# A selective scan whose direct pairs are fewer and spread, with state and output copies moved to other engines

**Trace summary.** One profiled execution on the slowest core, in us unless ns is written; L12 is line 12 of the kernel. 1 busy time (PEld: TensorE's weight loads), 2 busy tenths in 40 slices (PEclk: granted clock), 3 DMA queues, 4 the chain that ended last, 5 costly groups with the idle time before them and its releaser, 6 DMA issues. The chain is left out here.

```text
span 3124.2 us, 42536 instructions; the slowest of 8 cores (3110.1 to 3124.2 us)
## 1 busy us (share of the span) xinstructions
PE 2389.8 (76%) x13873; PEld 1219.7 (39%) x13873; DVE 2504.4 (80%) x2821; ACT 2249.8 (72%) x4231; POOL 2007.8 (64%) x937
## 2 busy tenths in 40 slices
PE   7666767767776676777776666776999999977776
PEld 3222222222222222222222222343699999943323
DVE  6669999999999999989999997675566666568883
ACT  2278877878888787877878775366476766659993
POOL 3279999988999899999999987000455555400001
PEclk9878887887888777777788887998999999989998
DMA  5053534435444353544435342002444444100000
GB/s 201 38 131 88 126 100 100 123 79 124 102 109 115 88 132 84 123 102 105 118 94 124 87 103 71 18 1 63 105 86 86 86 86 86 35 13 1 1 1 7
DMA packets 145021, 260.56 MB, mean 83 GB/s; under 512 B 22664, under 2 KB 81688, under 8 KB 143264
## 3 DMA queue, kind: packets, MB, share of 16 engines
q1 hardware_dynamic: 144800, 257.85, 34.3%
HBM read 112.40 MB, written 11.14 MB: 40 GB/s over the span
## 5 line engine op out<-in xcount | busy, mean ns | idle before, releaser
L1062 POOL TENSOR_TENSOR h<-h,c_rep 128x1024 f32<-128x1024 f32 x512 | 1197.8, 2364 | 121.5 <-ACT state L900 121.4
L721 PE MATMUL ps_inflow<-common_sb,ub_tok 128*128 128x128 f32 x2048 | 382.1, 330 | 285.4 <-DVE h L1032 284.5
L738 PE MATMUL ps_y<-h,common_sb 128*32 128x512 f32 x2048 | 589.5, 752 | 8.7 <-POOL h L1062 8.6
L1032 DVE TENSOR_TENSOR_SCAN h<-da_sb,state,ps_inflow 128x512 f32<-128x512 f32 x448 | 546.1, 1259 | 51.1 <-ACT da_sb L941 30.6
L1032 DVE TENSOR_TENSOR_SCAN h<-ps_da,state,h 128x512 f32<-128x512 f32 x448 | 547.1, 1262 | 39.9 <-issue 35.0
L645 POOL TENSOR_TENSOR h<-xt,b_rep 128x1024 f32<-128x1024 f32 x160 | 458.4, 2865 | 72.8 <-DMA xt<-poly 68.3
L721 PEld LDWEIGHTS ps_inflow<-common_sb,ub_tok 128*128 128x128 f32 x2048 | 268.7, 166 | 589.3 <-DVE h L1032 306.2
L2049 DVE TENSOR_TENSOR z_lo<-s_ps_z,z_hi 128x512 fp32r<-128x512 f32 x512 | 318.0, 683 | 196.0 <-ACT z_hi L2020 196.0
L889 ACT ACTIVATE ub_tok<-u_rows,b_tok 128x256 f32<-128x256 f32 x1024 | 452.9, 497 | 3.9 <-ACT u_rows L851 0.4
L2020 ACT ACTIVATE z_hi<-s_ps_z 128x512 fp32r<-128x512 f32 x512 | 265.1, 606 | 156.5 <-PE s_ps_z L1965 156.5
L900 ACT ACTIVATE state<-h 128x2 f32<-128x2 f32 x512 | 102.4, 200 | 343.6 <-DVE h L1032 342.5
(11 more groups left out here) (354 smaller groups left out, 4029.7 us busy)
## 6 DMA issues: line engine op xcount, KB each, us to landing
d_rep<-delta SPq DMA_DIRECT2D x512, 128.0 KB, 3.1
xt<-poly SPq DMA_DIRECT2D x512, 128.0 KB, 3.0
c_rep<-staged_bc SPq DMA_DIRECT2D x128, 256.0 KB
phi_in<-phi_table SPq DMA_DIRECT2D x128, 256.0 KB, 5.1
b_rep<-staged_bc SPq DMA_DIRECT2D x64, 256.0 KB
x_in<-x_rows SPq DMA_DIRECT2D x128, 64.0 KB, 4.8
xt<-in_x_cm_dram SPq DMA_DIRECT2D x8, 512.0 KB, 7.5
m_plus<-in_m_plus_dram SPq DMA_DIRECT2D x4, 1024.0 KB, 5.1
```

The lines of the kernel that those rows point to most:

```text
L721: mm = pe.transpose(ps_r[f][:, i * P:(i + 1) * P], ub[hf][:, i, f * QUADS + q, :], identity)
L738: pe.matmul(ps_y[part * DB:(part + 1) * DB, f, :], cm("sum4"), h[x % HR][:, f, :], start=False, stop=(n >= PAIRS - KINDS * QUADS + KINDS * ...
L1032: dve.tensor_tensor_scan(h[x % HR][:, f, order], da[v % RING][:, order], inflow, start, ALU.mult, ALU.add).then_inc(scanned, 1)
L1062: pool.tensor_tensor(h[x % HR][:, :, :], h[x % HR][:, :, :], halves(c_rep[:, g, :], 2), ALU.mult).then_inc(hc_ready, 1)
```

**Timings so far.**

| | before |
|---|---|
| time, median of 3 (range) | 3127.07 us (3123.05 to 3136.3) |
| time of the profiled execution, its span | 3126.02 us, 3124.2 us |
| busy over the span: PE, DVE, ACT, POOL | 2389.8, 2504.4, 2249.8, 2007.8 us |
| HBM read, written | 112.40 MB, 11.14 MB |
| granted TensorE clock, mean of the slowest core | 0.862 |

**Task.**

```python
xc = silu(conv3x3_depthwise(xi) + conv_b)            # 256 channels, 4096 places
xs = [xc by rows, xc by columns, and both reversed]   # 4 directions k
dts, Bs, Cs = split(x_proj_w[k] @ xs[k])              # 8, 16, 16 rows
delta = softplus(dt_w[k] @ dts + dt_b[k])
h[d, n] = exp(delta[d] * A[d, n]) * h[d, n] + delta[d] * x[d] * B[n]   # along the places
y[d]   = sum_n h[d, n] * C[n] + D[d] * x[d]           # summed over the 4 directions
```

**Modification.**

- Three groups of four pairs are turned (12 pairs a step, three buffers `ub`), and the four direct ones are those with n = 0, 4, 8, 12. All of these are scaled by GpSimd, into two buffers of their own (`direct`), not into `h`.
- The decay of turned pairs goes to four SBUF buffers, that of direct ones to PSUM (`ps_even`); even turned pairs take `ps_even` as inflow, odd ones `ps_odd`.
- The state's columns are copied by GpSimd, the output (`put_y`) by VectorE.
- `h` has 6 buffers in place of 8, and TensorE's sums are 5 pairs behind in place of 3.
- `xc` is written to HBM by rows and by columns in the convolution, and its pieces are loaded for each step: once for the projection and once for the weighing. The D term is a matmul with a diagonal matrix in the first eight steps; the turning of the upper half at the start goes.
- The loads are issued in another order, each behind the last use of its buffer.

```diff
-HALF = PAIRS // 2
-KINDS = 2
-POOL_N = (2, 4, 6, 10, 14)
+GROUP = (0, 1, 1, 1, 0, 1, 2, 2, 0, 2, 2, 3, 0, 3, 3, 3)
+QUAD = (0, 0, 1, 2, 1, 3, 0, 1, 2, 2, 3, 0, 3, 1, 2, 3)
+DIRECT_N = (0, 4, 8, 12)
-NEXT = 8
-HR = 8
-RING = 4
-LAG = 3
-PUT = 3
+HR = 6
+LAG = 5
+PUT = HR - 1
...
@@ conv_branch, ScalarE
+                def keep(c):
+                    act.wait_ge(half_done, 2 * c + 2)
+                    act.dma_start(xc_maps[0][:, :, c * CH:(c + 1) * CH],
+                                  xc[:, :, c * ROWS:(c + 1) * ROWS, :].rearrange("p f h w -> p f (h w)")).then_inc(rows_kept, 16)
+                    act.activation(xc_cols[:, :, :, c * ROWS:(c + 1) * ROWS].rearrange("p f w h -> p f h w"),
+                                   xc[:, :, c * ROWS:(c + 1) * ROWS, :], ACT.Copy).then_inc(cols_ready, 1)
...
+                act.wait_ge(cols_ready, CB)
+                act.dma_start(xc_maps[1][:, :, :], xc_cols[:, :, :, :].rearrange("p f w h -> p f (w h)")).then_inc(cols_stored, 16)
...
@@ selective_scan, TensorE
+                            if t < CB:
+                                mm = pe.matmul(ps_y[:, half, :], skip[:, half, :], xw[t % 2][:, half, :], start=True, stop=False)
+                            else:
+                                mm = pe.matmul(ps_y[:, half, :], identity, piece(y, t, half), start=True, stop=False)
...
-                for c in range(CB):
-                    turn_high(c)
...
@@ selective_scan, ScalarE
-                        if x:
-                            save(x - 1)
-                        if n == PUT and t:
-                            put_y(t - 1)
-                        if n < NEXT:
-                            scale_turned(t, 1, part_of(QN * TILES, n, NEXT))
...
+                        if n < 6:
+                            scale_turned(t, 2, part_of(QN * TILES, n, 6))
+                        elif n < 11:
+                            scale_turned(t, 3, part_of(QN * TILES, n - 6, 5))
+                        elif n >= 12 and t + 1 < T:
+                            if n in (12, 14):
+                                copy_u(t + 1, (12, 14).index(n))
+                            scale_turned(t + 1, 1, part_of(QN * TILES, n - 12, 4))
...
@@ selective_scan, VectorE
-                    if not is_turned(n) and n not in POOL_N:
-                        scale_direct(dve, t, n).then_inc(dbx_ready, 1)
...
+                def put_y(t):
+                    dve.wait_ge(y_summed, (t + 1) * 2 * PAIRS)
+                    if t == 0:
+                        dve.wait_ge(cols_stored, 16)
+                    dve.tensor_copy(piece(y, t), grid(ps_y[:, :, :])).then_inc(y_added, 1)
...
@@ selective_scan, GpSimd
                 for t in range(T):
                     for n in range(PAIRS):
+                        pool.wait_ge(scanned, 2 * x + 2)
+                        pool.tensor_copy(state[:, :, n:n + 1], h[x % HR][:, :, last:last + 1]).then_inc(state_saved, 1)
...
+                        if nn in DIRECT_N and t + later < T:
+                            scale_direct(t + later, nn)
                         pool.wait_ge(c_loaded[g], 16 * (t + 1))
                         pool.wait_ge(state_saved, x + 1)
...
@@ selective_scan, the sync queue, for each t
+                    load_c(t, 1)
+                    if t + 1 < T and t:
+                        load_weigh(t + 1)
+                    load_u(t, 0)
+                    load_u(t, 1)
+                    load_d(t, 0)
+                    load_u(t, 2)
+                    load_b(t)
+                    load_d(t, 1)
+                    load_u(t, 3)
+                    load_c(t, 2)
+                    load_d(t, 2)
+                    load_d(t, 3)
+                    load_c(t, 0)
+                    load_c(t, 3)
+                    if t + 3 < T:
+                        load_project(t + 3)
```

More of the change, by code:

```diff
@@ L369, in conv_branch @@
         half_done = p.sem("half_done")
+        cols_ready = p.sem("cols_ready")
+        rows_kept = p.sem("rows_kept")
         S4, K, ALLM = chosen.S4, chosen.K, chosen.ALLM
@@ L563, in selective_scan @@
         u_tok = p.sb("u_rows", [P, TILES, 2 * P])
-        ub = [p.sb(f"ub_tok{s}", [P, TILES, BLOCKS, QN * DB]) for s in range(2)]
+        ub = [None] + [p.sb(f"ub_tok{g}", [P, TILES, BLOCKS, QN * DB]) for g in range(1, NG)]
+        xw = [p.sb(f"xc_weigh{s}", [P, 2, CH]) for s in range(2)]
+        xp = p.sb("xc_project", [P, 2, CH])
+        skip = p.sb("skip_diag", [P, 2, P])
         d_rep = p.sb("d_rep", [P, QUADS, 2, CH])
@@ L567, in selective_scan @@
         c_rep = p.sb("c_rep", [P, NG, CH])
-        b_rep = p.sb("b_rep", [P, 2, CH])
+        b_rep = p.sb("b_rep", [P, CH])
         h = [p.sb(f"h{s}", [P, 2, CH]) for s in range(HR)]
+        direct = [p.sb(f"direct{s}", [P, 2, CH]) for s in range(2)]
         state = p.sb("state", [P, 2, PAIRS])
@@ L587, in selective_scan @@
         c_loaded = [p.sem(f"c_loaded{g}") for g in range(NG)]
-        b_loaded = [p.sem(f"b_loaded{g}") for g in range(2)]
+        b_loaded = p.sem("b_loaded")
         T = KD * CB
@@ L605, in rows_of, with last_of, two_turned_back, decay @@
             return ap.rearrange("p (a b) -> p a b", b=WW)
[L607 to L613, removed]
+        def last_of(table, which):
+            return max(n for n in range(PAIRS) if table[n] == which)
         def is_turned(n):
-            return n % KINDS == 1
+            return n not in DIRECT_N
         def turned_before(t, n):
[L620 to L645, removed]
+            return t * TURNED + sum(is_turned(i) for i in range(n))
+        def two_turned_back(x):
+            found = 0
+            while found < 2:
+                x -= 1
+                found += is_turned(x % PAIRS)
+            return x
+        def decay(t, n, f):
+            return da_sb[turned_before(t, n) % 2 * 2 + f] if is_turned(n) else ps_even[f]
+        def inflow_bank(n, f):
+            return (ps_odd if n % 2 else ps_even)[f]
+        def direct_before(t, n):
+            return t * len(DIRECT_N) + sum(i in DIRECT_N for i in range(n))
         def part_of(count, i, parts):
@@ L659, in project @@
                         pe.wait_ge(u_tok_ready, 2 * max(1, t - 1))
+                    if t < 2:
+                        pe.wait_ge(weigh_loaded[t], 16)
+                    else:
+                        pe.wait_ge(project_loaded, 16 * (t - 1))
+                    some = xw[t] if t < 2 else xp
                     for half in range(2):
-                        mm = pe.matmul(ps_u[0:XD, :], xproj[:, t // CB, half, :], piece(xc, t, half),
+                        mm = pe.matmul(ps_u[0:XD, :], xproj[:, t // CB, half, :], some[:, half, :],
                                        start=(half == 0), stop=(half == 1))
@@ L697, in prepare @@
                 def prepare(n, t):
-                    if n == 4 and t + 1 < T:
+                    if n == 1 and 0 < t < T - 2:
+                        turn_b(t + 2)
+                    if n == 6 and t + 1 < T:
                         expand_dt(t + 1, 1)
-                    if n == 10 and t + 2 < T:
+                    if n == 11 and t + 2 < T:
                         expand_dt(t + 2, 0)
-                    if n in (9, 11) and t + 1 < T:
-                        turn_u(t + 1, (9, 11).index(n))
-                    if n == 13 and t + 3 < T:
+                    if n in (10, 12) and t + 1 < T:
+                        turn_u(t + 1, (10, 12).index(n))
+                    if n == 14 and t + 3 < T:
                         project(t + 3)
-                    if n == 15 and t + 3 < T:
-                        turn_b(t + 3)
                 def turn(t, n):
@@ L729, in add_y @@
                             pe.wait_ge(y_added, t)
-                        else:
-                            pe.wait_ge(y_started, 1 + CB)
                         for half in range(2):
-                            pe.matmul(ps_y[:, half, :], identity, piece(y, t, half), start=True, stop=False)
+                            if t < CB:
+                                pe.wait_ge(skip_ready, 3)
+                                pe.wait_ge(weigh_loaded[t % 2], 16 * (t // 2 + 1))
+                                mm = pe.matmul(ps_y[:, half, :], skip[:, half, :], xw[t % 2][:, half, :], start=True, stop=False)
+                            else:
+                                mm = pe.matmul(ps_y[:, half, :], identity, piece(y, t, half), start=True, stop=False)
+                        mm.then_inc(y_begun, 1)
                     pe.wait_ge(hc_ready, x + 1)
-                    hf, q = place_of(n)
+                    q = QUAD[n]
                     for f in range(2):
@@ L738, in add_y @@
                         pe.matmul(ps_y[part * DB:(part + 1) * DB, f, :], cm("sum4"), h[x % HR][:, f, :],
[L739 to L748, removed]
-                for c in range(CB):
-                    turn_high(c)
+                                  start=False, stop=(n == last_of(QUAD, q))).then_inc(y_summed, 1)
```

(111 more changed lines are left out.)

107 lines of the change are left out of this document (48 added, 59 removed).

**After the run.** New time over old: 1.0212, so slower.

The changed kernel takes 3195.7 us (3193.35 to 3308.53, 4 runs) against 3127.36 us for the kernel before on the same chip: 1.0212 of its time, 95% interval 1.0184 to 1.0240, so 2.1% slower.

What follows compares the result with a forecast made beforehand. GpSimd was taken to bound a scan block at 50.2 us, 51.3 us with stalls; 32 x 2.7 = 86 us less, with 5 us left for start and reloads, gave 3,046 us, range 2,985 to 3,125 us.

Steps and rivals of the forecast that it cites:

- GpSimd bounds alone at 50.2 us: In a scan block of 16 pairs, GpSimd's 20 operations make 47.0 us; with 16 state copies about 50.2 us, the bound.
- with 1 us of stalls ... a block takes 51.3 us: In the scan, GpSimd's 50.2 us plus 1 us of stalls from lumpy work on other engines gives 51.3 us a block.
- 54 us a step: Starting point in the scan: about 1,730 us for 32 blocks of 16 pairs, some 54 us each before the change.
- foreseen 45.4 us: VectorE's work a scan block: 50.9 us less 7.0 for three scalings plus 1.5 for an output copy.
- 47 and 47.8: First figure, ScalarE's forecast work a scan block: 43.9 + 3.0 = 47 us, gaining 16 scalings, losing state and output copies.
- 46 and 42.2: First figure, TensorE's forecast work a scan block: 39.9 + 6 = 46 us with 32 added transposes, at clock 0.82.
- The strongest way to slower: In the scan, TensorE limits: at clock 0.67, 56 us a block, kernel about 3,190 us; slower in general had chance 0.12.
- about cancel: Dropped turning of the upper half at the start against 8 MB stored and reloaded: about equal, 5 us left for them.

**Why the prediction was wrong.**

The main cause of the 2.1% is that the change shortened the work of the limiting engines but put two new waits into every step of the scan, one on GpSimd and one on VectorE, and each costs time with the other removed.

The first: GpSimd is idle 6.0 us a step before a direct scaling, 5.2 of them by the profile's name for the load of the B rows, which is queued behind 16 other copies. The second: VectorE is idle 6.1 us a step until TensorE has made the sums that free a buffer of `h`. There are 6 such buffers, used in turn as a ring, and the sums come 5 pairs behind, so a scan needs sums that TensorE has only just reached; the kernel before had 8 buffers and sums 3 behind, and its scans had no such wait.

With the loads of B and C early the kernel took 1.0169 of the time before; with TensorE's two hold-ups eased (the projection one place later, the sum restarted by light matmuls) and the loads unchanged 1.0153; with both 1.0011, interval 0.9991 to 1.0032. So each alone brings 0.4 and 0.6 points, hardly more than the intervals leave in doubt, and both together 2.0. Putting the sums back to 3 behind, with the ring still 6 and the loads late, ended VectorE's wait for sums but gave 1.0296, as TensorE then waited 105.0 us of 800 for GpSimd's products.

The length of the scan, from the first scan's start to the last one's, was taken on different chips, but points the same way: on the median core it shrank from 1799.4 us to 1782.9, to 1777.0 and, with both, to 1737.9 us, that is by 16.5, 22.4 and 61.5 us; on the slowest core by 23.4, 21.8 and 50.1 us, nearly the sum of the two. That the two waits in part hide each other is therefore seen less surely than that both are there. The light restart also leaves out fp32 matmuls of 3.2 us a step and part of the result, so the last figure says what the waits and this work cost together, and is no repair.

Point by point:

- "GpSimd bounds alone at 50.2 us": the work was right within 1%. 20 operations of 2.36 us and 16 copies of 0.191 us are 50.3 us. Where nothing interrupts it, GpSimd takes 12.7 us from one direct scaling to the next, 50.7 us a step. Its scaling took 3.33 us beside VectorE's own and 2.35 us without; with VectorE's gone, the mean went from 2.87 to 2.36 us. The Trainium skill, in "GPSIMD Engine Reference", section Specifications, says that GpSimd's SBUF interfaces are shared with VectorE, with contention where VectorE has two SBUF inputs. By that rule, the trace agrees.
- **"with 1 us of stalls ... a block takes 51.3 us": this is the step that failed.** A step took 56.4 us. The sum took out the wait that the change removes (3.8 us for ScalarE's state copy) and put 1 us for all that it adds, where GpSimd came to wait 6.0 us a step for B and VectorE 6.1 us for sums. The new order of loads and the smaller ring were in the diff; the slack of an engine was read as its busy share, not as the distance in pairs between a buffer's last use and its next one.
- The prediction took the scan for 1,730 us, ending near 1,905 us, and so started from 54 us a step; the last scan starts at 1934.0 us, and a step took 55.0 us.
- VectorE: foreseen 45.4 us, measured 45.7; its output copy took 1.80 us on average in the window from 600 to 1000 us (1.55 over the kernel) where 1.5 was assumed. ScalarE: 47 and 47.8. TensorE: 46 and 42.2.
- The strongest way to slower had TensorE get in front by a falling clock and put about 3,190 us on it. That this is near the measured 3195.7 us is luck: VectorE did come to wait for TensorE, but by the order of TensorE's queue, and the granted clock rose, from 0.82 and 0.78 in the two windows of 400 us to 0.87 and 0.85.
- The start and the reloads "about cancel", with 5 us left for them: outside the scan the kernel grew by some 24 us. The first scan began 15.0 us later, because the first 0.5 MB loads of the convolved input waited behind the 4 MB store of its columns; with that store moved behind the first step's loads it began 13.4 us earlier. The end of the scan grew by 7.2 us, as the last output copy, now VectorE's, waits 13.2 us for the products and sums still to come; that was not tried.

```profile
2009.06 1.86 DVE L1029 COPY y_b<-ps_y 128x1024 f32<-128x1024 f32 x1 [13.21 <-PE ps_y L758]
```

- What the queue does was not in the sum at all. GpSimd started with the B rows 8.1 us after their issue, though to issue one of the copies before them took 0.6 us; issued ahead of eight of those copies, B cost GpSimd 26.2 us of 800 in place of 74.2, though 43.1 us of waiting for C rows further back in the queue came up in their stead. The Trainium skill, in "DMA: Bandwidth & Descriptors", section "Queues, rings and completion order", says that each DMA engine consumes the descriptors of a ring in order. By that rule, the trace agrees: what stands behind fewer copies is there sooner.

What stays open: with both waits eased a step still takes 54.9 us against GpSimd's 50.7 us without interruption. In 800 us, or 14.6 steps, VectorE then waits 52.4 us for ScalarE's decays and still 37.0 for sums, and GpSimd 33.6 us for B; whether the two-pair ring of decays, the pairing of the even bank, or ScalarE's own order holds it wasn't tried. Nor was a ring of 8 tried, for which SBUF has no room beside the new tiles.

**What to carry to other kernels.**

When four engines pass tiles round a ring, add up work for each engine, and then, for each buffer, count the places between its last use and its next: the ring's depth less the distance of the consumer must cover every long item in the consumer's queue. In this case a ring of 6 with the sums 5 behind left VectorE 6.1 us of waiting a step. A change that buys balance with shallower rings and later loads has to be priced by these distances. And where two waits lie side by side, remove both in one run before judging either.

**What the runs showed of the hardware that had not been expected.**

- GpSimd could start with a load of 256 KB, spread from 4 rows over 128 partitions, 8.1 us after its issue when 128 KB copies stood ahead of it. The queue issued eight such copies in 5.03 us, 0.6 us each, and took 11.2 us from the first of the 16 to this load.
- The state copy of 128 x 2 takes GpSimd 0.19 us, as much as ScalarE (0.20 us), but the product that waits for it starts 0.14 us after its end: from product to product it is 2.64 us with a state copy between them, 2.33 us with nothing. Gaps this small are in no list of waits.
- The output copy of 128 x 1024 from PSUM takes VectorE 1.20 us where it writes the image by rows and 1.9 us where it writes it by columns.
